# Residual addition of a pre-activation convolution moved from VectorE to an accumulating DMA

## The diff under test

VectorE no longer adds x and the bias. The rows are combined and finished in a work buffer, `part`, now with one slot per tensor. GpSimd queues a DMA per unit that adds `part` to xt. SyncE waits for that DMA before it stores the unit, and tells VectorE that the slot is free. The bias comes in with ScalarE's copy of the first half of bank 0. GpSimd's statistics are spread over the units, between its DMAs.

```diff
@@ -116,7 +81,7 @@
         prod = sb("prod", [P, 2, BANKS, 2 * MAXT * W])
         sums = sb("sums", [P, 2, 2 * MAXT * W])
         difs = sb("difs", [P, 2, 2 * MAXT * W])
-        part = sb("part", [P, MAXT, OUT, W])
+        part = sb("part", [P, 3, MAXT, OUT, W])
 
 
         ua = sb("ua", [P, 2, POINTS, KX, CH], F16)
@@ -202,6 +167,8 @@
         pool_set = sem("pool_set")
         rstd_ready = sem("rstd_ready")
         sp_passed = sem("sp_passed")
+        pool_passed = sem("pool_passed")
+        part_free = sem("part_free")
 
         normed = sem("normed")
         diffed = sem("diffed")
@@ -214,7 +181,7 @@
         copied = [sem(f"copied{b}") for b in range(BANKS)]
         halves = sem("halves")
         combined = sem("combined")
-        residual = sem("residual")
+        added = [sem(f"added{t}") for t in range(3)]
         finished = sem("finished")
         y_stored = [sem("y_stored0"), sem("y_stored1")]
 
@@ -305,8 +272,8 @@
                     for j in range(STEPS):
                         k = 8 * m + 4 * par + j
                         for t in (A, B, R):
-                            sp.wait_ge(finished, 3 * k + t + 1 + FREE)
-                            sp.sem_inc(sp_passed, 1)
+                            sp.wait_ge(added[t], 16 * (k + 1))
+                            sp.sem_inc(part_free, 1)
                             store(first, par, t, j)
                         if not (final and j >= 2):
                             sp.wait_ge(low_ready[R], k + 3)
@@ -491,8 +458,14 @@
                 n, g_par, c = 2 * TILES[j] * W, (j + t) % 2, t // 2
                 act.wait_ge(products, BANKS * (3 * k + t) + b + 1)
                 act.wait_ge((halves, finished)[b // 2], 3 * k + t + 1)
-                nc.scalar.mul(prod[:, g_par, b, 0:n], ps[:, BANKS * g_par + b, 0:n], unscale[:, c:c + 1])\
-                  .then_inc(copied[b], 1)
+                to, of = prod[:, g_par, b], ps[:, BANKS * g_par + b]
+                first = 0
+                if b == 0:
+
+                    first = n // 2
+                    nc.scalar.activation(to[:, 0:first], of[:, 0:first], ACT.Identity, bias=biases[:, c:c + 1],
+                                         scale=unscale[:, c:c + 1])
+                nc.scalar.mul(to[:, first:n], of[:, first:n], unscale[:, c:c + 1]).then_inc(copied[b], 1)
 
             act.wait_ge(weights_ready, 1)
             for b in (0, 1):
@@ -599,6 +572,15 @@
                 pick(rstd[:, par], rstd4, p, 11)
                 nc.gpsimd.tensor_tensor(shift[:, par], neg_group[:], rstd[:, par], ALU.mult).then_inc(rstd_ready, 1)
 
+            def add_x(k, t, par, j):
+
+                n = TILES[j]
+                y = xt[:, par, t, FIRST_ROW[j]:FIRST_ROW[j] + OUT * n].rearrange("p h w -> p (h w)")
+                pool.wait_ge(finished, 3 * k + t + 1 + FREE)
+                pool.sem_inc(pool_passed, 1)
+                nc.gpsimd.dma_start(y, part[:, t, 0:n].rearrange("p n i c -> p (n i c)"), accum_op=ALU.add)\
+                  .then_inc(added[t], 16)
+
             def statistics(p, par, steps_before=None):
                 split_means(p, steps_before or SUMS * p + EXTRA + 4)
                 group_spread(p)
@@ -609,10 +591,24 @@
             pool.wait_ge(pool_set, 3)
             pool.wait_ge(cleared, 6)
             statistics(0, 0, steps_before=SUMS + EXTRA - 1)
+            def body(m, last=False):
+                for par in (0, 1):
+                    final = last and par == 1
+                    p = 2 * m + par + 1
+                    for j in range(STEPS):
+                        k = 8 * m + 4 * par + j
+                        for t in (A, B, R):
+                            if not final and (j, t) == (1, A):
+                                split_means(p, SUMS * p + EXTRA + 4)
+                            if not final and (j, t) == (1, R):
+                                group_spread(p)
+                            if not final and (j, t) == (2, B):
+                                group_rstd(p, 1 - par)
+                            add_x(k, t, par, j)
+
             with pool.Fori(0, PAIRS // 2 - 1) as m:
-                statistics(2 * m + 1, 1)
-                statistics(2 * m + 2, 0)
-            statistics(PAIRS - 1, 1)
+                body(m)
+            body(PAIRS // 2 - 1, last=True)
 
 
         @block.vector
@@ -687,34 +683,21 @@
                 n = TILES[j]
                 if rows[0] == 0:
                     dve.wait_ge(halves, 3 * k + t + 1 + FREE)
+                    dve.wait_ge(part_free, 3 * k + t + 1)
                 for row in rows:
-                    if row == 2:
-                        ins.then_inc(combined, 1)
                     src, f = (sums, difs)[row % 2], 2.0 ** row
                     one, two = (src[:, g_par, i * n * W:(i + 1) * n * W].rearrange("p (t c) -> p t c", c=W)
                                 for i in (0, 1))
-                    ins = nc.vector.scalar_tensor_tensor(part[:, 0:n, row], two, f, one, ALU.mult, ALU.add)
+                    ins = nc.vector.scalar_tensor_tensor(part[:, t, 0:n, row], two, f, one, ALU.mult, ALU.add)
                 if rows[-1] == OUT - 1:
                     ins.then_inc(combined, 1)
 
-            def add_x(k, t, par, j):
+            def finish(k, t, g_par, j):
 
                 n = TILES[j]
-                y = xt[:, par, t, FIRST_ROW[j]:FIRST_ROW[j] + OUT * n].rearrange("p (t i) c -> p t (i c)", i=OUT)
-                p_ = part[:, 0:n].rearrange("p t i c -> p t (i c)")
-                for half, at in enumerate((slice(0, 2 * W), slice(2 * W, 4 * W))):
-                    dve.wait_ge(combined, 2 * (3 * k + t) + half + 1)
-                    ins = nc.vector.scalar_tensor_tensor(y[:, :, at], p_[:, :, at], biases[:, t // 2:t // 2 + 1],
-                                                         y[:, :, at], ALU.add, ALU.add)
-                ins.then_inc(residual, 1)
-
-            def finish(k, t, g_par, par, j):
-
-                n = TILES[j]
-                dve.wait_ge(residual, 3 * k + t + 1)
+                dve.wait_ge(combined, 3 * k + t + 1)
                 dve.wait_ge(copied[2], 3 * k + t + 1 + FREE)
-                y = xt[:, par, t, FIRST_ROW[j]:FIRST_ROW[j] + OUT * n]\
-                    .rearrange("p (t i) c -> p t i c", i=OUT)[:, :, 0:OUT:OUT - 1]
+                y = part[:, t, 0:n, 0:OUT:OUT - 1]
                 m05 = prod[:, g_par, 2, 0:2 * n * W].rearrange("p (i t c) -> p t i c", i=2, c=W)
                 nc.vector.tensor_tensor(y, m05, y, ALU.add).then_inc(finished, 1)
 
@@ -731,6 +714,7 @@
 
             for free in copied + [halves, finished]:
                 dve.sem_inc(free, FREE)
+            dve.sem_inc(part_free, 3)
 
 
             dve.wait_ge(weights_summed, 2)
@@ -835,10 +819,9 @@
                                 group_means(p)
                             if not final and (j, t) == (2, A):
                                 group_variances(p)
-                            add_x(k, t, par, j)
                             if prepares:
                                 low(q, t, jj)
-                            finish(k, t, g_par, par, j)
+                            finish(k, t, g_par, j)
 
             with dve.Fori(0, PAIRS // 2 - 1) as m:
                 body(m)
```

## The computation

```python
def _gn(v, G=32, eps=1e-5):
    g = v.reshape(B_, G, C_ // G, H_, W_)
    m = jnp.mean(g, axis=(2, 3, 4), keepdims=True)
    s = jnp.var(g, axis=(2, 3, 4), keepdims=True)
    return ((g - m) / jnp.sqrt(s + eps)).reshape(v.shape)

# _L0_conv_ref: 3x3 convolution, padding 1, stride 1, 192 -> 192 channels, plus bias
x = x + _L0_conv_ref(_gn(x), L0_conv_weight, L0_conv_bias)
```

## Baseline

| | |
|---|---|
| median of 3 runs | 1619.25 us (1608.66 to 1620.33) |
| span of the profiled execution | 1618.8 us |
| PE busy | 1478.5 us, 91% |
| DVE busy | 1543.7 us, 95% |
| ACT busy | 1000.9 us, 62% |
| POOL busy | 138.1 us, 9% |
| DMA | 241.82 MB, mean 149 GB/s; the main queue's packets take 51.7% of 16 engines' span |

### Profiler output for the unedited kernel

One profiled execution on the slowest core, in us unless ns is written; L12 is line 12 of the kernel. 1 busy time (PEld: TensorE's weight loads), 2 busy tenths in 40 slices (PEclk: granted clock), 3 DMA queues, 4 the chain that ended last, 5 costly groups with the idle time before them and its releaser, 6 DMA issues.

```text
span 1618.8 us, 53827 instructions
## 1 busy us (share of the span) xinstructions
PE 1478.5 (91%) x21764; PEld 1417.5 (88%) x21764; DVE 1543.7 (95%) x3356; ACT 1000.9 (62%) x1292; POOL 138.1 (9%) x327
## 2 busy tenths in 40 slices
PE   0598998989989899998989989899998989989998
PEld 0498998989979898898989989899898979989998
DVE  5898999999899999999999999999998999999999
ACT  6484674847648475585856748466574856748444
POOL 1102010100201002010010101001020010101000
PEclk9999999999999999999999999999999999999999
DMA  7363735548265383744737365383643747356343
GB/s 215 91 194 99 201 121 142 173 113 241 66 188 147 95 240 90 189 142 109 217 106 213 101 180 157 90 243 95 194 132 93 222 112 207 113 150 179 97 123 94
DMA packets 78283, 241.82 MB, mean 149 GB/s; under 512 B 13744, under 2 KB 28208, under 8 KB 71856
## 3 DMA queue, kind: packets, MB, share of 16 engines
q1 hardware_dynamic: 78000, 237.87, 51.7%
HBM read 80.94 MB, written 77.07 MB: 98 GB/s over the span
## 4 chain that ended last, share of the span: by engine, by line
issue 72%; PE 11%; POOL 7%; DVE 4%; DMA 3%; SPq 1%; ACT 1%; POOLq 0%; ACTq 0%; DVEq 0%
PE ps L359 11%; DMA xt<-w_cols 2%; DMA xt<-x 1%; POOL r L596 1%; POOL r L594 1%; POOL picked L572 1%; POOL dev L585 1%; POOL split_spread L567 0%; DVE diff L645 0%; POOL neg_group L573 0%; POOL split_spread L568 0%; POOL split_mean L568 0%; ACT prod L494 0%; DVE part L696 0%; DVE xt L707 0%
## 5 line engine op out<-in xcount | busy, mean ns | idle before, releaser
L359 PE MATMUL ps<-va,ua 128*128 128x224 f16 (+1 forms) x13824 | 1113.4, 251 | 96.4 <-DMA st<-vr 71.9
L359 PEld LDWEIGHTS ps<-va,ua 128*128 128x128 f16 x13824 | 909.0, 103 | 140.9 <-issue 112.9
L359 PE MATMUL ps<-st,ur 128*128 128x224 f16 (+3 forms) x4608 | 496.3, 250 | 0.0
L444 ACT CAST va<-v 128x1344 f16<-128x1344 f32 (+1 forms) x128 | 150.2, 1173 | 381.2 <-DVE v L665 381.2
L494 ACT ACTIVATE prod<-ps,unscale 128x448 f32<-128x448 f32 (+1 forms) x576 | 315.1, 580 | 45.2 <-PE ps L359 44.8
L359 PEld LDWEIGHTS ps<-st,ur 128*128 128x128 f16 (+1 forms) x4608 | 316.9, 103 | 6.4
L359 PE MATMUL ps<-st,us 128*128 128x224 f16 (+3 forms) x1536 | 290.1, 250 | 0.0
L359 PE MATMUL ps<-st,ul 128*128 128x224 f16 (+3 forms) x1536 | 289.9, 249 | 0.0
L707 DVE SCALAR_TENSOR_TENSOR xt<-part,biases,xt 128x448 f32<-128x448 f32 (+1 forms) x384 | 222.2, 620 | 0.0
L435 ACT ACTIVATE norm<-xt,shift,rstd 128x1008 f32<-128x1008 f32 (+1 forms) x192 | 213.3, 1111 | 0.0
L645 DVE TENSOR_TENSOR diff<-norm 128x896 f32<-128x896 f32 x192 | 185.9, 968 | 14.2 <-ACT norm L435 14.1
(11 more groups left out here) (85 smaller groups left out, 865.7 us busy)
## 6 DMA issues: line engine op xcount, KB each, us to landing
xt<-x SPq DMA_DIRECT2D x32, 1568.0 KB, 11.8
st<-vr SPq DMA_DIRECT2D x288, 174.0 KB, 3.5
out<-xt SPq DMA_DIRECT2D x96, 448.0 KB, 2.7
out<-xt SPq DMA_DIRECT2D x128, 224.0 KB, 3.0
xt<-x SPq DMA_DIRECT2D x32, 784.0 KB, 16.9
st<-vr SPq DMA_DIRECT2D x96, 173.9 KB, 3.8
st<-vr SPq DMA_DIRECT2D x96, 87.0 KB, 2.4
out<-xt SPq DMA_DIRECT2D x32, 112.0 KB, 2.2
```

Of the source, the lines that this page charges most:

```text
L359: mm = nc.tensor.matmul(ps[at, BANKS * g_par + b, at_cols], lhs, tile_of(i, which, kx), start=(i_term == 0), stop=(i_term == len(terms) - 1))
L444: nc.scalar.copy(to[:, :, :, 1:1 + W].rearrange("p t s c -> p (t s) c"), v[:, 0:n].rearrange("p t s c -> p (t s) c")).then_inc(high_ready, 1)
```

## A guess before measuring

It took TensorE's waits at changes of pair, behind the R unit's stacking copies, to help set the pace beside VectorE. 1619.25 + 45 (15 longer waits) + 4 (the end) is about 1668 us; predicted 1665 us, range 1605 to 1715 us.

## On the chip

The edit cost 7.6% of the run time.

The changed kernel takes 1736.87 us (median of 4 runs, 1735.36 to 1748.70), the kernel before on the same chip 1616.08 us (4 runs, 1608.66 to 1620.33). The ratio is 1.0756, with a 95% interval from 1.0694 to 1.0819: 121 us slower.

What follows compares the result with a forecast made beforehand.

Steps and rivals of the forecast that it cites:

- The direction and the reason for it: Whole kernel: slower, since VectorE's freed 222.2 us mostly turn idle and the DMA joins TensorE's wait chain; slower by over 1%: 0.68.
- The price of the DMA: Accumulating DMA of 448 KB, which SyncE waits for: estimated 4 to 7 us, against 2.7 us for a plain store.
- The growth of the wait at the change of pair: TensorE's first matmul of a new pair: wait grows by 3 to 5 us net, 15 times 3 us is 45 us.
- the forecast had allowed 1.2: R unit of step 2: taking the additions off VectorE shortens the chain to the stacking copies by only 1.2 us.
- the loads of x start later; I leave a few us for that: Later loads of x and 75 MB more DMA traffic: a few us, against a few that TensorE gains from VectorE's lag.
- the rest of the added traffic: The adds move 75 MB more through DMA engines about half busy; a few us left for this and later loads.
- its strongest way to the other side: Change of pair: VectorE's lag, not the DMA, holds the chain; copies start earlier, giving 1580 us; faster by over 1%: 0.16.
- TensorE's 75 us of waits: TensorE's idle time outside the prologue, about 75 us in 15 changes of image pair, mostly one wait per pair.
- those 4.08 us: TensorE's wait at the first matmul of a new pair, taken as ended by the R unit's chain of step 2.

## Afterwards

### Why the prediction was right on the direction and wrong on the size

**The direction and the reason for it held.** The prediction said that VectorE, busy 95% of the span, doesn't set the pace alone. TensorE's waits do, and the wait at each change of pair is ended by the stacking copies of the R tensor, which SyncE would now queue only after the accumulating DMA. The kernel became slower, 1736.87 us against 1616.08 us, and VectorE's 193 us bought nothing. The main cause is the accumulating DMA in SyncE's order ahead of those copies: with the copies queued ahead of that wait and nothing else changed, the ratio to the kernel before fell from 1.0756 to 1.0106. (This was on another chip; with TensorE's loop rewritten as well it was 1.0184 on a third, so that about one of these 6.5 points stays open.)

**The price of the DMA held.** The estimate was 4 to 7 us; it took 5.8 us (median of all of 448 KB), and 4.8 us in the R unit of step 2, the one in this chain. The growth of the wait at the change of pair was forecast as 3 to 5 us each, 45 us in 15 by the low end; it was 2.1 us each (76.0 to 107.2 us). SyncE began the copies 7.3 us behind VectorE's finish of that unit in place of 1.8 us (means of 15). Against that, VectorE, relieved, finished the unit 2.1 us earlier, where the forecast had allowed 1.2: at one change of pair it was done at 932.01 us before, 0.19 us ahead of TensorE's last unit of step 3 (932.20), and at 989.99 us after, 2.21 us ahead of it (992.20). And about 1.1 us per pair of TensorE's idling falls into the last unit of the pair and is not in the 2.1.

**The step that failed: "the loads of x start later; I leave a few us for that", and the rest of the added traffic.** The forecast added 49 us, the runs show 121. Three terms were missing.

- The chain has a second place per pair. At the end of step 0 the DMA of the R unit runs beside the next pair's loads of x and takes 10 us (833.38 to 843.34), not 5.8. Behind it the stacking copies for step 2 come too late: 33.1 us of gaps that did not exist. With the DMA cut to 64 KB, which leaves out most of the addition, these gaps were 3.5 us.
- Traffic has a price of its own. The prediction took the DMA engines as half busy and left a few us for it, against a few to be gained. The kernel before, with DMAs of the same sizes running beside it between spare buffers and nobody waiting for them but GpSimd (whose statistics were spread as in the change), took 1662.20 us against 1611.63 us, a ratio of 1.0321.
- Gaps are paid for again behind them. TensorE's busy time grew by 28.3 us with the same matmuls, at a mean granted clock of 0.947 in place of 0.975. Small gaps, most of them in the last unit of a pair, added 18.6 us; their cause is not shown.

Order and traffic do not add up: a DMA of 64 KB in the place of the whole one cost 1.9 points, the traffic alone 3.2, both 7.6; with the copies ahead, the whole DMA cost 1.1 and the one of 64 KB 0.7.

**Not covered: what the wait at the change of pair was made of.** The prediction took it as a wait for the copies, and its strongest way to the other side, 1580 us, had half of TensorE's 75 us of waits go once the copies start earlier. The trace names the copies at 9 of the 15 changes, but not at the one that the prediction quotes: those 4.08 us are put down to "issue", and the first image's copies had landed by 842.65 us, 2.3 us before TensorE began (844.93). Starting the copies earlier in the kernel before gave 1.0041, no gain. Some 4 of the 5 us are the jump back of TensorE's own loop, which passes at the same time as the waits for data. There are two of these: the copies, and VectorE's low part for the next pair, which ended 12 of the 15 gaps once the copies came early.

With the copies ahead and a DMA of 64 KB the changed kernel was at 1.0065, and the gap of 4 us stood at the 14 changes with a jump and not at the 15th. With TensorE's loop written for two pairs a turn, 6 jumps in place of 14, and nothing else changed, it fell to 0.9880, and the gaps of 4 us stood at the 6 jumps alone. The same rewriting with VectorE's additions still in place and the copies ahead gave 0.9996, with gaps of about 3 us that VectorE ended. So VectorE's relief could not have paid more than about 1.4 us at each change of pair while that jump was there (5.4 us of gap before, 4.0 with every wait for data gone), whatever the DMA cost.

The Trainium skill has the rule (Runtime: NRT & Kernel Launch, in "Instruction fetch mechanics"): a taken branch whose target is not in the window of code at hand makes the engine fetch it by DMA before it goes on. The traces agree: in the two kernels with a DMA of 64 KB and the copies ahead, one packet of 16 KB of an instruction queue starts 0.8 to 1.7 us into the gap at each of the 20 jumps, while at the 10 changes without one TensorE goes on with a gap of 0.7 us or less. That TensorE waits for just this packet is not shown.

### What to carry to other kernels

When an operation moves from an engine to a DMA, list everything that stands behind that DMA in the order of the queue that waits for it: what it delays can cost more than what it does, and an independent transfer on which the bottleneck engine depends should be queued ahead of the wait. Price the DMA where the queues are fullest (10 us beside the loads, against a median of 5.8), and expect latency and traffic to make each other worse. Before you credit a change with a wait that it shortens, look at an instance of that wait without the suspected cause, here the one change of pair with no jump, to see which part of it can go at all. Then take the suspected cause out in a run: another wait can hide it, as in the changed kernel, where the change without a jump had a gap of 8.4 us.

### What the runs showed of the hardware

- The jump back of TensorE's loop over one pair (1,344 matmuls, and 16 for averages) cost 3.6 to 4.4 us each time where no data was late, with "issue" as what ended it. VectorE's gap behind its own jump, also put down to "issue", is about 1.5 us (9.0 us in 6, in the changed kernel with the copies ahead and a DMA of 64 KB).
- An accumulating DMA from SBUF to SBUF took 5.8 us (median) for 448 KB, 4.0 us for 224 KB and 3.1 us for 64 KB, of which GpSimd spent 0.87 us on queueing it. Beside the loads of x, in the first step of a pair, it took longer at either size: 13.8 us with 448 KB and 13.2 us with 64 KB in the B unit, 10.2 and 6.6 us in the R unit (medians of 16). Its packets took 25.0% of the engines' span for 77.08 MB, those of the other queue 48.0% for 237.87 MB: 1.6 times as much for a byte (25.0 / 77.08 against 48.0 / 237.87). The Trainium skill (DMA: Bandwidth & Descriptors, in "Anatomy of one DMA") fits a DMA issued from GpSimd as 2.0 us plus the bytes at 436 GB/s. That would be an estimated 3.05 us for 448 KB and 2.15 us for 64 KB; the accumulating ones here took 5.8 and 3.1 us, and the measurement decides.
- GpSimd could queue the 192 DMAs with little delay: its busy time rose from 138.1 to 278.2 us, 16% of the span, and 173 of them were queued 0.6 us behind VectorE's finish. The other 19 came 1.3 to 2.1 us behind it, 15 of these right after GpSimd's averaging input.
